# Hybrid transformer block: the routed layer's norm, gate and ranks moved into the attention steps, norms and remainders on GpSimd, the relative bias as stacked 32-row parts

## The diff under test

- **Gate in the attention step.** In the step that follows batch n's own, after its projection, VectorE takes its statistics (head 5), GpSimd normalises it, SyncE stores its rows, TensorE turns it (head 12) and computes the logits (head 14), the turned copy is stored too, VectorE compares, GpSimd ranks. For the last batch this happens in the closing step, where no other work is left. The routed layers begin at `choose`; in `f` the turned rows are read back from memory, and one-hot work and shared tiles alternate.
- **GpSimd.** The attention norm of batches 2 to 7, the split remainder of x and that of K go from VectorE to GpSimd.
- **Stacked bias.** The relative bias is held as three bf16 parts, stacked on partitions 0 to 95. Per block it is added by up to four matmuls, each into 32 output partitions, with 128x32 weights and at most 144 columns. What the skipped corner needs (mask) comes from 12 extra rows in the contraction of the column scores.
- The waiting buffers `yg` of stage `m` go from 8 to 6, and the `settle` counters are dropped.

```diff
+    def add_bias(self, bank, col, h, width):          # stage a
+        for at in range(0, P, TILE):                  # TILE = 32, NEAR = TILE + 112 = 144
+            wide = min(NEAR, width - at)
+            ins = self.nc.tensor.matmul(bank[at:at + TILE, col + at:col + at + wide], self.stack[:],
+                                        self.keybias[:, h, 0:wide], start=False, stop=True, skip_group_check=True)
+        return ins
...
                 (9, "turn_ctx", 1, "cur"), (10, "v", 0, "new"), (11, "turn_max", 0, "new"),
+                (12, "gate_turn", 0, "old"), (13, "turn_ctx", 2, "cur"),
+                (14, "gate", 0, "old")]
...
                     for blk, col, width in held:
-                        for bias, wide in tables.key_parts(h, width):
-                            ins = nc.tensor.matmul(col_ps[i][:, col:col + wide], identb[:], bias, start=False,
-                                                   stop=True, skip_group_check=True)
+                        ins = tables.add_bias(col_ps[i], col, h, width)
...
+            def normalise(m):                         # attention, GpSimd; m >= 2 does the norm too
...
+                for k in range(KB):
+                    ins = nc.gpsimd.tensor_scalar(xn[:, k, :], resid[:, bass.ds(m * KB + k, 1), :].squeeze(1),
+                                                  meanvar[:, k, 0:1], rstd[:, k:k + 1], ALU.subtract, ALU.mult)
+                ins.then_inc(s["xn_ready"], 1)
+            def normalise_rows(n, turned):            # attention, GpSimd
+                pool.wait_ge(s["g_mv"], n + 1)
...
+                for k in range(KB):
+                    ins = nc.gpsimd.tensor_scalar(gx[:, k, :], resid[:, KB * n + k, :], gmeanvar[:, k, 0:1], grstd[:, k:k + 1],
+                                                  ALU.subtract, ALU.mult)
+                ins.then_inc(s["gx_ready"], 1)
+            def rank(n):                              # attention, GpSimd; five operations as in ffn before
...
+            def low_of_x(m, number):
+                pool.wait_ge(s["work_read"], number + 1)
+                nc.gpsimd.tensor_tensor(xl[:], xnT[m % 2][:], xh[:].bitcast(F32), ALU.subtract).then_inc(s["xl_ready"], 1)
...
+                if like >= 1:                         # attention, SyncE
+                    sp.wait_ge(s["gx_ready"], b)
+                    sp.dma_start(gate.rows[SEQ * (b - 1):SEQ * b, :].rearrange("(k p) d -> p k d", p=P),
+                                 gx[:]).then_inc(s["rows_stored"], 16)
...
+                    sp.dma_start(gate.cols[b - 1], gxT[:]).then_inc(s["cols_stored"], 16)
...
             # ffn, VectorE
-            norm_stats(0)
-            norm_stats(1)
-            for b in range(NB):
-                norm(b)
...
-                    logits(b - 1)
...
+            choose(0)
+            choose(1)
+            top_gap(0)
+            top_gap(1)
+            place()
+            experts()
+            for q in range(4):
+                hots(q)
+                if early:
+                    tile(q)
             if early:
+                tile(4)
             index_made()
             if early:
+                for i in range(5, NB):
+                    tile(i)
...
             # ffn, TensorE
-            turn_x(0)
-            for b in range(NB):
...
-                gate(b)
-                if early and b >= 3:
-                    tile(b - 3)
...
             ranks()
             if early:
+                for i in range(3):
+                    tile(i)
             order(0)
             order(1)
             if early:
+                tile(3)
+                tile(4)
             order(2)
             order(3)
             if early:
+                for i in range(5, NB):
+                    tile(i)
```

More of the change, by code:

```diff
@@ L161, in store, with spread @@
         dst = self.scratch.rearrange("t h c n -> h t c n")
-        for t in range(3):
+        for t in range(4):
             sp.dma_start(dst[:, t], self.parts[:, t, :].unsqueeze(1).broadcast_to([H, self.COPIES, NV])).then_inc(
                 self.s["stored"], 16)
-        sp.wait_ge(self.s["stored"], 48)
-    def spread(self, sp, t, tile, at, width, sem):
-        for a in range(P // self.COPIES):
+        sp.wait_ge(self.s["stored"], 64)
+    def spread(self, sp, t, tile, first, count, at, width, sem):
+        for a in range(count // self.COPIES):
@@ L177, in spread_keys, with load_corners @@
     def spread_keys(self, sp):
-        self.spread(sp, 0, self.keyhigh, 0, NEAR, "key_spread")
-        self.spread(sp, 1, self.keylow[:].bitcast(BF16), 0, NEAR, "key_spread")
-    def zero_far(self, pool):
-        self.nc.gpsimd.memset(self.rowbias[:, :, 0:2 * P], 0.0).then_inc(self.s["far_zeroed"], 1)
+        for t in range(3):
+            self.spread(sp, t, self.keybias, TILE * t, TILE, 0, NEAR, "key_spread")
+    def load_corners(self, sp, q, k):
+        for which, tile in enumerate((q, k)):
+            sp.dma_start(tile[CORNER:CORNER + CORNERS, :, :],
+                         self.corner[which].unsqueeze(1).broadcast_to([CORNERS, H, SEQ])).then_inc(self.s["corner_loaded"], 16)
@@ new lines, in corners_loaded @@
+    def corners_loaded(self, pe, par):
+        pe.wait_ge(self.s["corner_loaded"], 32 * (par + 1))
+    def zero_far(self, pool):
+        nc = self.nc
+        nc.gpsimd.memset(self.rowbias[:, :, 0:2 * P], 0.0).then_inc(self.s["far_zeroed"], 1)
+        pool.wait_ge(self.s["far_zeroed"], 1)
+        nc.gpsimd.memset(self.keybias[3 * TILE:, :, :], 0.0).then_inc(self.s["spare_zeroed"], 1)
+        pool.wait_ge(self.s["spare_zeroed"], 1)
+        nc.gpsimd.memset(self.stack[3 * TILE:, :], 0.0).then_inc(self.s["spare_zeroed"], 1)
+        for t in range(3):
+            at = slice(TILE * t, TILE * (t + 1))
+            pool.wait_ge(self.s["spare_zeroed"], 2 + t)
+            nc.gpsimd.tensor_copy(self.stack[at, :], self.identb[at, at]).then_inc(self.s["spare_zeroed"], 1)
+        pool.wait_ge(self.s["spare_zeroed"], 5)
@@ L207, in make_vectors @@
         link(nc.vector.memset(vec[:, 1, 2 * P:], MASK))
[L208 to L212, removed]
+        nc.vector.tensor_copy(parts[:, 3, :], vec[:, 1, :])
+        for t in range(2):
+            link(nc.vector.tensor_copy(parts[:, t, :], vec[:, 0, :]))
+            link(nc.vector.tensor_tensor(vec[:, 0, :], vec[:, 0, :], parts[:, t, :], ALU.subtract))
+        nc.vector.tensor_copy(parts[:, 2, :], vec[:, 0, :]).then_inc(self.s["vec_ready"], 1)
     def banks_free(self, pe):
@@ L261, with add_bias, attention @@
     keys_ready = rows_ready
-    def key_parts(self, h, width):
-        return [(self.keymask[:], P)]
+    def add_bias(self, bank, col, h, width):
+        return self.nc.tensor.matmul(bank[:, col:col + P], self.identb[:], self.keymask[:], start=False, stop=True,
+                                     skip_group_check=True)
     def row_bias(self, h, width):
         return self.rowmask[:, SEQ - width:]
-def attention(nc, name, resid, ident, identb, half_power, passed, w, relative, scratch, maxima, zeros, loaded, whole=None,
+def attention(nc, name, resid, ident, identb, half_power, gate, w, relative, scratch, maxima, zeros, loaded, whole=None,
               wsplit=None, pending=None):
@@ new lines, in rank, with link @@
+            def rank(n):
+                count = 4 * n
+                def link(ins):
+                    nonlocal count
+                    count += 1
+                    ins.then_inc(s["rank_chain"], 1)
+                    pool.wait_ge(s["rank_chain"], count)
+                pool.wait_ge(s["compared"], n + 1)
+                link(nc.gpsimd.tensor_tensor(beats[:], beats[:], gate.tri[:].unsqueeze(1).broadcast_to([P, KB, E, E]), ALU.mult))
+                link(nc.gpsimd.tensor_tensor(less[:], beats[:], beats[:].rearrange("p k e f -> p k f e"), ALU.subtract))
+                for width in (4, 2):
+                    link(nc.gpsimd.tensor_tensor(less[:, :, :, 0:width], less[:, :, :, 0:width],
+                                                 less[:, :, :, width:2 * width], ALU.add))
+                nc.gpsimd.tensor_tensor(gate.margin[:, KB * n:KB * (n + 1), :], less[:, :, :, 0], less[:, :, :, 1],
+                                        ALU.add).then_inc(s["ranked"], 1)
+                pool.wait_ge(s["ranked"], n + 1)
@@ L522, in gather_rows @@
                     return
+                if n >= YG and first == 0:
+                    pool.wait_ge(s["mixed"], 2 * (n - YG) + 2)
                 for r in range(first, last):
@@ L544, in rows @@
             def rows(n, par, h):
+                if isinstance(n, int) and n < 2 and h == 0:
+                    tables.corners_loaded(pe, par)
                 if h % HH == 0:
@@ L624, in use @@
                         ins = nc.tensor.transpose(work[:, P * k:P * (k + 1)], osb[arg % 2][:, P * k:P * (k + 1)], ident[:])
+                elif what == "gate_turn":
+                    pe.wait_ge(s["gx_ready"], n + 1)
+                    for k in range(KB):
```

(147 more changed lines are left out.)

331 lines of the change are left out of this document (145 added, 186 removed).

## The computation

```python
x = x + attn_a(layernorm(x))      # 16 heads of 8, causal, relative bias rel_emb[bucket(i-j)]
x = x + ffn(layernorm(x))
x = x + attn_b(layernorm(x))      # 16 heads of 8, causal, no bias
x = x + ffn(layernorm(x))         # the same weights again
# ffn on xf (4096 x 128):
logits = xf @ gate_w + gate_b                       # 8 experts
top_w, top_i = top_k(logits, 2); gw = softmax(top_w)
out = sum_e combine[:, e] * (gelu(xf @ w1[e] + b1[e]) @ w2[e] + b2[e])   # hidden 512
shared = gelu(xf @ ws1 + bs1) @ ws2 + bs2
return out + shared
```

## The kernel as it stood

| | us |
|---|---|
| measured, median of 3 (lowest to highest) | 1617.8 (1615.68 to 1620.65) |
| the profiled execution, own time | 1623.57 |
| its span in the trace | 1621.8 |

### Profiler output for the unedited kernel

The page is one execution under the profiler, slowest core; times in us unless marked ns, Lnnn a source line. Parts: engine busy times, 40 slices in busy tenths (PEclk is TensorE's granted clock), DMA queues, the critical chain, the costliest instruction groups (busy, mean ns, idle before and its releaser), DMA issues. The chain is left out here.

```text
span 1621.8 us, 26936 instructions
## 1 busy us (share of the span) xinstructions
PE 1242.4 (77%) x8806; PEld 840.9 (52%) x8806; DVE 1095.3 (68%) x3541; ACT 832.3 (51%) x1646; POOL 563.7 (35%) x658
## 2 busy tenths in 40 slices
PE   1449999999994866997515789999999435999970
PEld 0126666666654755886402445545454333887860
DVE  4657887877716584774468788888973664776772
ACT  1116666566562545775311546666657104776740
POOL 4102222122005425773165431111100546774176
PEclk9879999999995887999856799999999655999995
DMA  4823333343101013889334132222210203889222
GB/s 105 116 53 89 96 97 102 97 110 100 44 3 59 20 53 78 246 244 187 115 68 102 34 72 63 61 57 51 56 31 4 65 24 91 247 245 231 83 77 71
DMA packets 104808, 151.95 MB, mean 94 GB/s; under 512 B 24790, under 2 KB 78614, under 8 KB 101398
## 3 DMA queue, kind: packets, MB, share of 16 engines
q1 hardware_dynamic: 93532, 128.97, 29.2%
q0 software_dynamic: 9984, 20.47, 7.2%
q10 hardware_dynamic: 1152, 0.79, 0.2%
HBM read 108.38 MB, written 41.80 MB: 93 GB/s over the span
## 5 line engine op out<-in xcount | busy, mean ns | idle before, releaser
L780 DVE CUSTOM_DVE_ANT_0 a_row_ps<-a_row_ps,a_rowbias 128x512 f32<-128x512 f32 (+3 forms) x512 | 234.6, 521 | 73.7 <-PE a_row_ps L554 63.7
L780 DVE CUSTOM_DVE_ANT_0 m_row_ps<-m_row_ps,m_rowmask 128x512 f32<-128x512 f32 (+3 forms) x512 | 234.1, 523 | 48.2 <-PE m_row_ps L554 41.3
L671 ACT ACTIVATE a_prob<-a_col_ps 128x512 f32<-128x512 f32 (+1 forms) x384 | 176.3, 528 | 85.1 <-PE a_col_ps L573 79.2
L671 ACT ACTIVATE m_prob<-m_col_ps 128x512 f32<-128x512 f32 (+1 forms) x384 | 174.4, 535 | 66.8 <-PE m_col_ps L573 66.7
L554 PE MATMUL m_row_ps<-m_ks,m_qs 128*128 128x512 bf16 (+3 forms) x512 | 124.8, 325 | 60.0 <-DVE m_rowmax L780 34.7
L568 PE MATMUL a_col_ps<-a_qs,a_ks 128*128 128x512 bf16 (+3 forms) x512 | 133.9, 303 | 16.4 <-DMA a_qs<-maxima 16.4
L554 PE MATMUL a_row_ps<-a_ks,a_qs 128*128 128x512 bf16 (+3 forms) x512 | 110.2, 316 | 46.2 <-DVE a_rowmax L780 24.4
L1540 DVE TENSOR_TENSOR f_hl<-f_hid,f_hh 128x512 fp32r<-128x512 f32 x124 | 88.2, 735 | 74.2 <-ACT f_hh L1353 72.6
L568 PE MATMUL m_col_ps<-m_qs,m_ks 128*128 128x512 bf16 (+3 forms) x512 | 119.5, 309 | 12.8 <-DMA m_qs<-maxima 10.6
L573 PE MATMUL a_col_ps<-a_keyhigh,identb 128*128 128x240 bf16 (+1 forms) x512 | 123.2, 256 | 0.0
L573 PE MATMUL a_col_ps<-a_keylow,identb 128*128 128x240 f16 (+1 forms) x512 | 117.1, 256 | 0.0
(11 more groups left out here) (381 smaller groups left out, 3052.0 us busy)
## 6 DMA issues: line engine op xcount, KB each, us to landing
f_w<-w_halves SPq DMA_DIRECT2D x46, 512.0 KB, 5.4
g_w<-w_halves SPq DMA_DIRECT2D x46, 512.0 KB, 5.0
w_halves<-a_pair SPq DMA_DIRECT2D x18, 512.0 KB, 2.8
qk_parts<-a_qkp SPq DMA_DIRECT2D x48, 128.0 KB, 2.5
qk_parts<-m_qkp SPq DMA_DIRECT2D x48, 128.0 KB, 2.3
y_rows<-f_yrow SPq DMA_DIRECT2D x23, 256.0 KB, 5.3
y_rows<-g_yrow SPq DMA_DIRECT2D x23, 256.0 KB, 5.0
a_pair<-in_whole SPq DMA_DIRECT2D x18, 256.0 KB, 2.6
```

Source lines behind the costliest of these rows:

```text
L671: nc.scalar.activation(prob[PBUF[h]][:, SEQ * i:SEQ * i + width], col_ps[i][:, 0:width], ACT.Exp).then_inc(s["exp_done"], 1)
L780: ins = nc.vector.tensor_tensor_reduce(row_ps[i][:, col:col + width], row_ps[i][:, col:col + width], bias, 1.0, MASK, ALU.add, ALU.max, ro ...
```

## On the chip

Change in run time: -4.7%.

| | us |
|---|---|
| before, median | 1617.0 |
| changed, median of 4 (lowest to highest) | 1541.3 (1536.1 to 1543.8) |
| ratio, 95% interval | 0.953 (0.950 to 0.955) |
| span of the profiled execution | 1542.1 (before 1621.8) |

A forecast was written before the change was run, and what follows sets the result against it. Bounds: chains of small jobs at the routed layers' fronts, TensorE in attention a. Terms -63 (front f), -50 (front g), +26 (closing chains), -22 (attention a), 0 (attention m) sum to -109, giving 1508 us, range 1470 to 1548.

The forecast's parts named there:

- The main cause: Fronts of routed layers f and g, chains of small jobs with TensorE about half busy: 63 and 50 us less.
- Closing chain, 13 us each: End of each attention: a serial chain for its last batch, about 13 us each, 26 us more in all.
- The new fronts: Layer f: front of some 153 us becomes 90, 63 less; layer g: a chain of about 55 us stays, 50 less.
- Attention a, 22 us forecast: Attention a: cheaper bias matmuls free TensorE; 3 us less of each 48 us step, 22 us in all.
- The price of the old bias: Attention a: about 0.24 us a bias matmul against 0.07 for a 32-row one, freeing TensorE some 100 us.
- VectorE then sets the pace: Attention a: with TensorE freed, VectorE, 16.20 of 20 us busy, limits the gain to 3 us a step.
- Attention m, no change forecast: Attention m: nothing gained, VectorE's relief going against GpSimd's added work.
- The slower way: Both attentions: late GpSimd norm and remainders hold every step 9 us, returning 140 us, for 1645 us; chance of slower 0.03.

## Afterwards

### Why the prediction was right, and why the gain was 76 us and not 109

**The main cause held.** The forecast was a faster kernel, because the routed layers' norm, gate and ranks run where the attentions have room. Measured: the time from an attention's last output copy to the first hidden matmul of a routed tile fell from 142.9 to 105.0 us in the first routed layer and from 100.6 to 68.3 us in the second, 70.2 us together. With only the gate taken out of the attention steps again (and the old fronts back) the kernel took 1606.2 us instead of 1541.3: 65 of the 76 us gained are this move. The time lies 7 us inside the slow end of the stated range (1470 to 1548 us). The profiled spans differ by 79.7 us where 109 were forecast; of the 29 us missing, 17 are in the fronts with their closing chains, 11.5 in attention a and 2 in the stretch of attention m, and 1 us came back at the end.

**Closing chain, 13 us each: right.** The last batch's statistics, GpSimd norm, turning, logits and ranks run alone at the end of each attention, in 13.4 us.

**The new fronts were sized right, the old ones were not.** The prediction put the first routed layer's front at 90 us without the closing chain, and what is left of the second's at 55. Measured: 105.0 - 13.4 = 91.6 us and 68.3 - 13.4 = 54.9 us. The 91.6 us come from two terms that missed by some 5 us each in opposite ways: 15 us in place of some 20 before the first shared tile, and 76.6 us in place of 71 for the tiles with the one-hot work. The prediction subtracted the new fronts from 153 and 108 us, ends read off 20 us windows; by the start of the first routed matmul the old fronts took 142.9 and 100.6 us. The gains without the chains are 51 and 46 us, not 63 and 50: some 16 us of the 29. For the second front the prediction's numbers do not meet: 108 less the 55 that stay is 53, where it took 50.

**Attention a, 22 us forecast, 10.5 measured: the step came near the forecast by another road, and the ends got longer.** Forecast were 3 us of each step, because cheaper bias matmuls free TensorE. The five steps between the second and the seventh V copy (V is copied once a step) gave 2.5 us each. But with the attention norm and the remainders put back on VectorE a step took 48.3 us, against 46.5 in the changed kernel and 49.0 before: 1.8 us are GpSimd's, and the stacked bias with its order and the gate's jobs gave 0.7. That 3 us was nearly met is luck. The fill before the second V copy got 6 us shorter, and the ends took back the rest: the last step 3.2 us more, at a granted clock of 0.93 instead of 1.00, and the closing part, from the last V copy to the last output copy, 4.7 us more, at 0.97 instead of 1.00. Within the fill the first V copy came 4.7 us later, and as much later with the stacked bias alone in the kernel before.

**The price of the old bias was wrong.** The prediction took the busy time of a group over its count, 0.24 us for a bias matmul with 128 output rows and 0.07 us for one of 32. Matmuls overlap in the profile: the old ones are drawn 0.27 us long and start 0.10 us apart. In one head, from the first weight load of its column scores to the first of its row scores, 1.19 us passed before (305.29 to 306.48 us in the timeline) and 1.09 us after (305.14 to 306.23). Put alone into the kernel before, the stacked bias made a step 49.7 instead of 49.0 us long and the kernel no faster (1621.6 us, ratio 1.002, 1.000 to 1.005). In the changed kernel it is helped by the new order, which gathers the 32-row matmuls of a head in one group: with the old order there a step of attention a took 50.2 us instead of 46.5, which makes a change from full to 32-row matmuls cost about 0.11 us. That is an estimate that puts the whole difference down to the form; in attention m, where these matmuls have the full form, a step took 45.3 us with either order. The old bias within the changed kernel was not run. The Trainium skill, TensorEngine Tiling (Array Packing), section Key Properties, states that changing the tiling mode drains TensorE. The trace is in line with that, with 64.2 us of unexplained pauses before the bias weight loads in the old order against 14.4 in the new one.

**That VectorE then sets the pace: half right.** With the norm and the remainders back on VectorE, 13.7 us of work over four steps, these grew by 7.1 us and the kernel by 16 us, to 1557.4. VectorE and TensorE share the pace, at 80 to 84% and 93 to 97% busy.

**Attention m, no change forecast: two effects that cancel, and one of them was not seen.** A step went from 46.0 to 45.3 us: against the relief of VectorE (with norm and remainders back a step took 47.3 us) stand the gate's jobs (without them it took 44.4). GpSimd's added work, which the prediction set against the relief, did not hold the steps. But the closing part grew from 45.3 to 52.6 us. The prediction didn't price the new order of the column matmuls: the biases come behind the scores of all three banks. Where ScalarE sets the pace, as in the closing part, it then waits 0.43 us or more at most heads, and a head takes 1.8 instead of 1.3 us. With only the order put back that part took 47.0 us. With only the gate's jobs gone it took 49.4 us, so these have a share too.

**The slower way, GpSimd late at TensorE's slots and 9 us more a step, did not come:** the steps in the middle of both attentions got shorter, 49.0 to 46.5 us and 46.0 to 45.3 us, though GpSimd's work over four steps of attention a rose from 45 to 97 us. Its sum was off by a little too: 1508 + 140 is 1648 us, not 1645.

So the outcome is the moved fronts (65 us) plus the attentions' own 11 us: GpSimd's share of 16 us and the bias with its order in the steps, less what the order and the gate's jobs cost in the closing parts. The parts of this second sum were measured from the changed kernel or from the kernel before, and need not add up. The fewer waiting buffers of attention m and the dropped counters are in the changed kernel too and were not tried alone. Without the gate's jobs the steps of attention a were longer, 47.8 us, at a granted clock of 0.96 instead of 1.00 that fell once in each step, right behind waits of TensorE for VectorE's maxima; that the gate's matmuls prevent this was not tried.

### What to carry to other kernels

Price a stream of matmuls by the distance of their starts in the timeline, not by a group's busy time over its count, and take the ends of a stretch from the first start of a named instruction, not from coarse windows. When work that waits for all batches is moved to where each batch becomes ready, what stays is the last batch's chain; size that and the remaining front by their rows. Group the small-form matmuls, but look at what the grouping does to the banks: one order won 3.7 us a step where the bias matmuls have the small form, nothing in the steps where they have the full one, and lost 0.5 us a head where ScalarE set the pace, so it may be chosen for each stage.

### What was not expected of the hardware

- Sixteen 32-row bias matmuls of at most 144 columns are drawn within 0.42 us, 54.1 us for 2048 of them (0.026 us each), when they stand in one group; in three groups a head the same 2048 keep TensorE busy 100.9 us.
- VectorE's `highhot` operation (128x1472, f16 from f32) took 1.68 us alone and 4.13 us when it began while GpSimd multiplied the part before it, as the tile view and the timeline of layer `g` in the changed kernel show. It ended 1.5 us after the multiply (1257.8 against 1256.3), and `lowhot`, begun just before the multiply, took 2.28 us, as it does alone. So it looks as if `highhot` waited for the end of the multiply and did not run slower beside it. The 2.30 us a piece that the prediction used was the mean of three at 1.68 us and one at 4.13.

```profile
L1549 DVE TENSOR_TENSOR g_highhot<-g_lane,g_high x4: 1679/2907/4133, 1249.9 to 1263.7; 128x1472 f16<-128x1472 f32 x4
```

```profile
1251.48 2.28 DVE L1552 TENSOR_TENSOR g_lowhot<-g_lane,g_low 128x2048 f16<-128x2048 f32 x1
1251.65 4.62 POOL L1263 TENSOR_TENSOR g_highid<-g_highhot,g_token 128x1472 f16<-128x1472 f16 x1 [11.45 <-DVE g_highhot L1549]
1253.69 4.13 DVE L1549 TENSOR_TENSOR g_highhot<-g_lane,g_high 128x1472 f16<-128x1472 f32 x1
```
